# Four graph layers in one pipelined program: new orders for every engine's list

## The chip, the cores and the metric

One core of a Trainium2 chip runs the program alone. The metric is the device time of one execution in microseconds; the time of a kernel is the median of several executions. The profile is of one further execution, taken by the hardware profiler.

## What is computed

128 graphs of 128 nodes with 256 features each (x: 128 x 128 x 256, float32) share one adjacency matrix. Each of four layers normalises, applies a ReLU, runs a graph operator and adds the result to x:

```python
h = jnp.maximum(_layernorm(x, axis=-1), 0.0)
x = x + _L0_gnn_ref(h, adj, L0_gnn_W, L0_gnn_b)      # linear parts, aggregated over neighbours
h = jnp.maximum(_layernorm(x, axis=-1), 0.0)
x = x + _L1_gnn_ref(h, adj, L1_gnn_W, L1_gnn_a_src, L1_gnn_a_dst)   # masked attention, logits e_src + e_dst
h = jnp.maximum(_layernorm(x, axis=-1), 0.0)
x = x + _L2_gnn_ref(h, adj, L2_gnn_W, L2_gnn_a)      # the same kind, 128 wide, [out, h] joined
h = jnp.maximum(_layernorm(x, axis=-1), 0.0)
x = x + _L3_gnn_ref(h, adj, L3_gnn_Wq, ...)          # attention of 8 heads of 32
```

## The kernel before, in words

Two graphs are one pair, and 64 pairs go through the program. The work on a pair is cut into some 90 operations, each bound to one engine and known by a name. TensorE (PE) has: h0t to h3t (transposes of the normalised rows of layers 0 to 3), m0, m1 (layer 0's projections of the two graphs), s0 (its aggregation), wh0_mm, wh1_mm (layer 1's projections), e1t, e2t (transposes of the exponentials), x2_mm, x3_mm (attention of layers 1 and 2), hh_mm (layer 2's projection), qt_mm, kt_mm, v_mm, scores, pt0 to pt3 (transposed probabilities), ot_mm (attention) and x4_mm of layer 3. The wide projections are done as three products of rounded parts (a high and a low part of each operand; L901 to L903). ScalarE (ACT) rounds and copies what lies in PSUM (h0t_hi, mj_hi0, mj_hi1, wh0, wh1, ht2, hh, at1, at2, v, p3t_0 to p3t_3, ot_hi) and takes exponentials (exp1, exp2, exp3_0 to exp3_3). VectorE (DVE) has statistics, low parts, masks and maxima, sums and reciprocals. GpSimd (POOL) normalises (y0 to y3), adds biases (r0, r3), scales probabilities (p3_0 to p3_3) and gathers dst1 and dst2. SyncE (SP) issues transfers.

The logits of layers 1 and 2 need a column of values as a row on all partitions. For the 55 pairs in the middle this goes through DRAM: dst1 (or dst2) is gathered by GpSimd when the copy wh1 (or hh) is there, `write_row` (L251) writes 1 KB, `spread_row` (L257) reads it back on 128 partitions into db, and z1 (or z2) on ScalarE (L764) adds it. For the first four and the last five pairs TensorE spreads it (d1, d2).

Every engine runs its own list in order, and semaphores alone connect the lists. A list is a function `step(t)`, called for each t; it names the engine's operations in a fixed order, and the table `LAG` says which pair each one takes in step t (pair t - LAG). One turn of TensorE's list, in which every operation comes once for some pair, is a step below. The table `BANKS` gives each product one of the eight PSUM banks, the operation that begins its use and those that free it; `bank_free` (L219) finds the former user of a bank in TensorE's order and waits for what frees it. So the order of the lists decides both how long something has to wait for its turn and which banks are shared by whom. SP's list is in order too: a `spread_row` holds SP until the row's write has landed, a `load` until y0 and r0 of the pair two before have read the buffer, a `store` until x4 is made.

Ahead of the steps come 20 products that do nothing but run TensorE, the transposed adjacency, and once, at its turn, `multiply_weights` (products), which needs the weights of layers 1 and 2 and wo from DRAM.

```python
def due(t, operation):
    return 0 <= t - LAG[operation] < NP

def passed(eng, name, p, back=0):
    if p - back >= 0:
        eng.wait_ge(S[name], p + 1 - back)
```

Of the kernel before, what the change touches and what calls it, by code (L numbers as in the profile page):

```python
# [14 lines left out]
D = 256  # L15
DC = D // P
G = 2
F1 = 128
# [10 lines left out]
LAG = {  # L29
# [16 lines left out]
    "x4b": (6, "x4_mm", ('x4',)),  # L46
    "prep": (4, "products", ('w1_split',)),
    "m1": (0, "m1", ('mj_lo1', 't0_1')),
    "qt": (1, "qt_mm", ('qt',)),
    "m0": (5, "m0", ('mj_lo0', 't0_0')),  # L50
    "kt": (6, "kt_mm", ('kt',)),
    "at2": (2, "e2t", ('at2',)),
    "d1": (4, "d1", ('z1',)),
    "pt0": (0, "pt0", ('p3t_0',)),
    "h2t": (1, "h2t", ('ht2',)),
    "pt2": (3, "pt2", ('p3t_2',)),
    "x3b": (2, "x3_mm", ('x3',)),
    "pt3": (4, "pt3", ('p3t_3',)),
    "hh": (6, "hh_mm", ('hh',)),
# [5 lines left out]
    "prepa": (0, "adj_spread", ('adj_rows',)),  # L65
    "ot": (4, "ot_mm", ('ot_lo',)),
    "at1": (6, "e1t", ('at1',)),
    "pt1": (3, "pt1", ('p3t_1',)),
    "h0t": (2, "h0t", ('h0t_lo',)),
    "x2b": (6, "x2_mm", ('x2',)),  # L70
    "wh0": (5, "wh0_mm", ('wh0',)),
    "wh1": (1, "wh1_mm", ('wh1',)),
    "v": (2, "v_mm", ('v',)),
    "h3t": (5, "h3t", ('h3t_lo',)),
    "d2": (4, "d2", ('z2',)),
    "x1b": (3, "s0", ('x1',)),
# [9 lines left out]
def gnn_kernel(nc, x, adj, w0t, bias0, w1, w1t, a1, w2, w2t, a2, wqt, bq, wkt, bk, wvt, bv, wot, bo, out):  # L86
# [7 lines left out]
    with ExitStack() as ctx:  # L94
# [140 lines left out]
        def _(sp):  # L235
# [23 lines left out]
            def step(t):  # L259
                if due(t, "row_in1") and not at_an_end(t - LAG["row_in1"]):  # L260
                    spread_row(1, t - LAG["row_in1"])
                if due(t, "row_out2") and not at_an_end(t - LAG["row_out2"]):
                    write_row(2, t - LAG["row_out2"])
                if due(t, "row_in2") and not at_an_end(t - LAG["row_in2"]):
                    spread_row(2, t - LAG["row_in2"])
                if due(t, "load") and t - LAG["load"] >= 2:
                    load(t - LAG["load"])
                if due(t, "row_out1") and not at_an_end(t - LAG["row_out1"]):
                    write_row(1, t - LAG["row_out1"])
                if due(t, "store"):  # L270
                    store(t - LAG["store"])
# [18 lines left out]
        def _(pool):  # L290
# [82 lines left out]
            def step(t):  # L373
                if due(t, "y3"):
                    normalise(3, x3, t - LAG["y3"])
                if due(t, "r0"):
                    biased_x0(t - LAG["r0"])
                if due(t, "dst1") and not at_an_end(t - LAG["dst1"]):
                    gather_dst(1, wh, "wh", last_of("wh0", "wh1"), D + 1, t - LAG["dst1"])
                if t == LAG["w3_low1"]:  # L380
                    low_w3(1)
                if t == LAG["w3_low3"]:
                    low_w3(3)
                if due(t, "veps0") and t > LAG["veps0"]:
                    shifted_variance(0, t - LAG["veps0"])
                if due(t, "nm0") and t > LAG["nm0"]:
                    negative_mean(0, "y0", t - LAG["nm0"])
                if due(t, "p3_0"):
                    normalise_p3(0, t - LAG["p3_0"])
                if due(t, "rstd0") and t > LAG["rstd0"]:  # L390
                    inverse_deviation(0, t - LAG["rstd0"])
                if due(t, "p3_3"):
                    normalise_p3(3, t - LAG["p3_3"])
# [4 lines left out]
                if t == LAG["deg_b_made"]:  # L398
                    prepare_deg_b()
# [4 lines left out]
                if t == LAG["w3_low2"]:  # L404
                    low_w3(2)
                if due(t, "veps1"):
                    shifted_variance(1, t - LAG["veps1"])
                if due(t, "r3"):
                    biased_x3(t - LAG["r3"])
# [4 lines left out]
                if due(t, "y1"):  # L414
                    normalise(1, x1, t - LAG["y1"])
                if due(t, "x3_tail"):
                    x3_tail(t - LAG["x3_tail"])
                if due(t, "p3_2"):
                    normalise_p3(2, t - LAG["p3_2"])
                if due(t, "p3_1"):  # L420
                    normalise_p3(1, t - LAG["p3_1"])
                if due(t, "y0") and t > LAG["y0"]:
                    normalise(0, x0, t - LAG["y0"])
                if due(t, "dst2") and not at_an_end(t - LAG["dst2"]):
                    gather_dst(2, hh, "hh", "hh", F1 + 1, t - LAG["dst2"])
                if due(t, "veps3"):
                    shifted_variance(3, t - LAG["veps3"])
                if due(t, "nm3"):
                    negative_mean(3, "y3", t - LAG["nm3"])
                if t == LAG["w3_low0"]:  # L430
                    low_w3(0)
                if due(t, "rstd3"):
                    inverse_deviation(3, t - LAG["rstd3"])
                if due(t, "rsum1"):
                    clear_empty_rows(t - LAG["rsum1"])
# [11 lines left out]
        def _(dve):  # L447
# [155 lines left out]
            def step(t):  # L603
                if due(t, "qt"):
                    add_bias("qt", qt, bq_sb, float(DH) ** -0.5, t - LAG["qt"])
                if due(t, "t0_1"):
                    add_own(1, t - LAG["t0_1"])
                if due(t, "rsum2"):
                    inverse_sum(2, "rsum2", "x3", t - LAG["rsum2"])
                if due(t, "stats0") and t > LAG["stats0"]:  # L610
                    stats_of(0, x0, t - LAG["stats0"])
                if due(t, "mj_lo0"):
                    low_mj(0, t - LAG["mj_lo0"])
                if due(t, "rsum3_1"):
                    inverse_sum3(1, t - LAG["rsum3_1"])
                if due(t, "rsum3_2"):
                    inverse_sum3(2, t - LAG["rsum3_2"])
                if due(t, "kt"):
                    add_bias("kt", kt, bk_sb, 1.0, t - LAG["kt"])
                if due(t, "rsum3_0"):  # L620
                    inverse_sum3(0, t - LAG["rsum3_0"])
                if due(t, "nmax1"):
                    mask_logits(1, mask, t - LAG["nmax1"])
                if due(t, "x3"):
                    sum_x3(t - LAG["x3"])
                if due(t, "t0_0"):
                    add_own(0, t - LAG["t0_0"])
                if due(t, "stats3"):
                    stats_of(3, x3, t - LAG["stats3"])
                if due(t, "mv3"):  # L630
                    mean_and_variance(3, t - LAG["mv3"])
                if t == LAG["w0_low"]:
                    low_w0()
                if due(t, "rsum1_any"):
                    inverse_sum(1, "rsum1_any", "x2", t - LAG["rsum1_any"])
                if due(t, "h1t_lo"):
                    relu_transposed_low(1, ht1_r, last_of("wh0_mm", "wh1_mm"), t - LAG["h1t_lo"])
                if due(t, "nmax3_1"):
                    mask_scores(1, t - LAG["nmax3_1"])
# [498 lines left out]
```

## Time and profile before

| | |
|---|---|
| median of three executions | 1259.63 us (1258.14 to 1261.18) |
| profiled execution: its span | 1270.7 us (no time beside the span is given for it) |
| TensorE busy | 1244.1 us (98%) |
| weight loads of TensorE | 1143.5 us (90%) |
| VectorE busy | 1073.1 us (84%) |
| GpSimd busy | 1066.2 us (84%) |
| ScalarE busy | 1042.1 us (82%) |
| mean granted clock of TensorE | 0.993 |
| DMA | 53.59 MB, 42 GB/s in the mean |

The span runs from the first to the last instruction. TensorE's products are pipelined: a product's row in a timeline is longer than the distance to the next one's start, so its time in the list is read from start to start. "Idle before" in square brackets is how long the engine had nothing to run, with what ended it.

### The profile page before, as it was taken

What the parts mean: (1) busy time and instruction counts of PE and PEld (TensorE: products, weight loads), DVE (VectorE), ACT (ScalarE), POOL (GpSimd) and SP (SyncE); (2) the same over time, 40 slices, a digit from 0 to 9 for tenths busy, and PEclk for the clock granted to TensorE, in tenths of its full rate; (3) what the DMA queues carried; (4) which work ended last, traced back from release to release, by engine and by line L of the source; (5) the groups of instructions that cost most, each with busy time, mean ns of one, the idle gap of its engine ahead of it and who ended that gap; (6) DMA issues with size and microseconds to landing.
All of it is one profiled execution on the core that took longest, in us unless ns stands there. A gap on an engine that the chain in (4) does not pass through costs nothing. (4 is left out here: it accounts for less than half of the span.)

```text
span 1270.7 us, 43666 instructions
## 1 busy us (share of the span) xinstructions
PE 1244.1 (98%) x12253; PEld 1143.5 (90%) x12253; DVE 1073.1 (84%) x5137; ACT 1042.1 (82%) x3911; POOL 1066.2 (84%) x1914
## 2 busy tenths in 40 slices
PE   8899999999999999999999999999999999999997
PEld 6789999999999999999899999899999989999986
DVE  5788888888988888888888888888988888888883
ACT  3578888888888888888788888788888888898996
POOL 6879888888888888888788888889888888887773
PEclk8999999999999999999999999999999999999998
DMA  4011221222222321221211222322222312211000
GB/s 127 26 23 22 52 43 36 52 36 43 52 39 40 52 45 35 51 47 32 52 32 47 48 35 48 48 34 50 48 36 47 48 31 52 48 27 31 19 19 34
DMA packets 70604, 53.59 MB, mean 42 GB/s; under 512 B 20704, under 2 KB 70368, under 8 KB 70368
## 3 DMA queue, kind: packets, MB, share of 16 engines
q1 hardware_dynamic: 67888, 49.09, 20.0%
q8 instruction: 104, 1.70, 0.7%
q14 instruction: 132, 1.08, 0.6%
q10 hardware_dynamic: 2480, 1.71, 0.5%
HBM read 33.89 MB, written 16.89 MB: 40 GB/s over the span
## 5 line engine op out<-in xcount | busy, mean ns | idle before, releaser
L795 ACT ACTIVATE exps<-masked,nmax 128x128 f32<-128x128 f32 x1024 | 397.5, 398 | 0.0
L335 POOL TENSOR_SCALAR y<-x,nm,rstd 128x256 f32<-128x256 f32 x512 | 281.0, 557 | 23.4 <-issue 21.8
L364 POOL TENSOR_TENSOR probs<-exps,rsum 128x512 f32<-128x512 f32 x256 | 263.5, 1041 | 10.4 <-PE bank L1019 5.6
L577 DVE CUSTOM_DVE_ANT_0 masked<-bank,mask 128x128 f32<-128x128 f32 x1024 | 227.8, 284 | 2.9 <-PE bank L1011 2.8
L795 ACT ACTIVATION_READ_ACCUMULATOR exps<-masked,nmax 128x1 f32 x1024 | 202.3, 198 | 0.0
L486 DVE BATCH_NORM_STATS2 stats<-x 128x6 f32<-128x256 f32 x512 | 190.8, 414 | 8.7 <-DMA x<-in_x 7.2
L901 PE MATMUL bank<-w_hi,ht_hi 128*128 128x512 f32 (+1 forms) x512 | 187.7, 367 | 2.1 <-DVE ht_lo L524 2.1
L327 POOL TENSOR_TENSOR rstd<-veps,power 128x2 f32<-128x2 f32 x256 | 182.8, 714 | 0.1
L524 DVE SCALAR_TENSOR_TENSOR ht_lo<-bank,ht_hi 128x512 fp32r<-128x512 f32 x192 | 131.0, 682 | 57.1 <-ACT ht_hi L726 56.8
L903 PE MATMUL bank<-w_hi,ht_lo 128*128 128x512 f32 (+1 forms) x512 | 175.6, 343 | 0.0
L902 PE MATMUL bank<-w_lo,ht_hi 128*128 128x512 f32 (+1 forms) x512 | 175.3, 342 | 0.0
L726 ACT ACTIVATE ht_hi<-bank 128x512 fp32r<-128x512 f32 x192 | 115.8, 603 | 71.3 <-PE bank L911 66.0
L911 PE MATMUL bank<-ident,y 128*128 128x128 f32 x1024 | 156.3, 275 | 5.0 <-POOL y L335 3.2
L1019 PE MATMUL bank<-ident,probs 128*128 128x128 f32 x1024 | 153.2, 273 | 0.6 <-DVE t L509 0.6
L803 ACT ACTIVATE probs3t<-bank 128x512 f32<-128x512 f32 x256 | 137.9, 595 | 3.4 <-PE bank L1019 3.4
L732 ACT ACTIVATE mj_hi<-bank 128x256 fp32r<-128x256 f32 x128 | 49.2, 384 | 103.0 <-PE bank L903 95.7
L911 PEld LDWEIGHTS bank<-ident,y 128*128 128x128 f32 x1024 | 116.2, 141 | 16.4 <-issue 6.4
L1019 PEld LDWEIGHTS bank<-ident,probs 128*128 128x128 f32 x1024 | 119.9, 141 | 2.0 <-issue 2.0
L903 PEld LDWEIGHTS bank<-w_hi,ht_lo 128*128 128x128 f32 x512 | 97.7, 191 | 12.1
L901 PEld LDWEIGHTS bank<-w_hi,ht_hi 128*128 128x128 f32 x512 | 97.8, 191 | 10.7 <-DVE ht_lo L524 2.6
L902 PEld LDWEIGHTS bank<-w_lo,ht_hi 128*128 128x128 f32 x512 | 97.5, 190 | 8.6
L311 POOL TENSOR_SCALAR veps<-mv 128x2 f32<-128x2 f32 x256 | 59.2, 231 | 52.2 <-DVE mv L495 31.5
(122 smaller groups left out, 3737.5 us busy)
## 6 DMA issues: line engine op xcount, KB each, us to landing
x<-in_x SPq DMA_DIRECT2D x64, 256.0 KB, 5.0
out<-x SPq DMA_DIRECT2D x64, 256.0 KB, 6.2
db<-rows SPq DMA_DIRECT2D x110, 128.0 KB, 4.1
rows<-dst SPq DMA_DIRECT2D x110, 1.0 KB, 4.1
probs<-in_w0t ACTq DMA_DIRECT2D x1, 256.0 KB, 5.6
probs<-in_w0t SPq DMA_DIRECT2D x1, 256.0 KB, 6.7
probs<-in_w1t ACTq DMA_DIRECT2D x1, 256.0 KB, 6.7
exps<-in_wot SPq DMA_DIRECT2D x1, 256.0 KB, 7.4
```

Source lines behind the costliest of these rows:

```text
L327: pool.tensor_tensor(rstd[i][:, b], veps[i][:, b], power[:], ALU.pow).then_inc(S[f"rstd{i}"], 1)
L335: last = pool.tensor_scalar(y[i][:, b, g], src[:, bx, g], nm[i][:, s, g:g + 1], rstd[i][:, s, g:g + 1], ALU.add, ALU.mult)
L364: pool.tensor_tensor(probs3[:, p % BUFFERS["probs3"], j], exps3[:, p % BUFFERS["exps3"], j], rsum3[:, s, j].unsqueeze(2).to_broadcast([P, ...
L486: last = dve.bn_stats(stats[i][:, b, g], src[:, bx, g])
L577: last = dve.tensor_tensor_reduce(masked3[:, b, j, i], bank_of(f"sc{j}")[:, i * P:(i + 1) * P], mask[:], scale=-1.0, scalar=-MASKED, op0=A ...
L795: last = act.activation(exps3[:, b, j, i], masked3[:, p % BUFFERS["masked3"], j, i], ACT.Exp, bias=nmax3[:, s, j, i:i + 1], scale=-1.0, ac ...
L803: act.activation(probs3t[:, b, j].rearrange("p b n -> p (b n)"), bank_of(f"pt{j}")[:], ACT.Copy).then_inc(S[f"p3t_{j}"], 1)
L901: pe.matmul(out_ap, lhs[0], rhs[0], start=start, stop=False)
L902: pe.matmul(out_ap, lhs[0], rhs[1], start=False, stop=False)
L903: return pe.matmul(out_ap, lhs[1], rhs[0], start=False, stop=stop)
L911: last = pe.transpose(bank_of(f"h{i}t")[:, (c * G + g) * P:(c * G + g + 1) * P], y[i][:, b, g, c * P:(c + 1) * P], ident[:])
L1019: last = pe.transpose(bank_of(f"pt{j}")[:, i * P:(i + 1) * P], probs3[:, p % BUFFERS["probs3"], j, i], ident[:])
```

## The change

The operations, their instructions, their buffers and the transfers stay. What is new are the order of the operations in all five lists, the `LAG` of nearly every operation, and the banks of PSUM, a line of each here:

```diff
 LAG = {
-       "row_in1": 1, "row_out2": 2, "row_in2": 2, "load": -4, "row_out1": 0, "store": 7, "x4_mm": 7, "products": 0, "m1": -1, "qt_mm": 4, "m0": -1,
...
+       "adj_spread": -31, "h1t": 2, "scores": 6, "e1t": 3, "ot_mm": 8, "h0t": 0, "wh0_mm": 2, "x2_mm": 3, "wh1_mm": 2, "v_mm": 6, "pt1": 7,
...
 BANKS = {
...
-    "pt2": (3, "pt2", ('p3t_2',)),
...
+    "pt2": (1, "pt2", ('p3t_2',)),
...
     "sc0": (1, "scores", ('nmax3_0',)),
```

The numbers were drawn by a planner that assumes a time for each operation and transfer; for transfers it now assumes the upper tenth of their times. SP's list in full:

```diff
             def step(t):
+                if due(t, "row_out2") and not at_an_end(t - LAG["row_out2"]):
+                    write_row(2, t - LAG["row_out2"])
+                if due(t, "store"):
+                    store(t - LAG["store"])
+                if due(t, "row_in2") and not at_an_end(t - LAG["row_in2"]):
+                    spread_row(2, t - LAG["row_in2"])
+                if due(t, "row_out1") and not at_an_end(t - LAG["row_out1"]):
+                    write_row(1, t - LAG["row_out1"])
+                if due(t, "load") and t - LAG["load"] >= 2:
+                    load(t - LAG["load"])
                 if due(t, "row_in1") and not at_an_end(t - LAG["row_in1"]):
                     spread_row(1, t - LAG["row_in1"])
-                if due(t, "row_out2") and not at_an_end(t - LAG["row_out2"]):
-                    write_row(2, t - LAG["row_out2"])
-                if due(t, "row_in2") and not at_an_end(t - LAG["row_in2"]):
-                    spread_row(2, t - LAG["row_in2"])
-                if due(t, "load") and t - LAG["load"] >= 2:
-                    load(t - LAG["load"])
-                if due(t, "row_out1") and not at_an_end(t - LAG["row_out1"]):
-                    write_row(1, t - LAG["row_out1"])
-                if due(t, "store"):
-                    store(t - LAG["store"])
```

TensorE's list over one turn, from h1t on, by the names of the operations (before, then now):

```
before: h1t scores ot_mm e1t pt1 h0t x2_mm wh0_mm wh1_mm v_mm h3t s0 x4_mm m1 qt_mm m0 kt_mm e2t pt0 h2t pt2 x3_mm pt3 hh_mm
now:    h1t scores e1t ot_mm h0t wh0_mm x2_mm wh1_mm v_mm pt1 h3t s0 x4_mm m1 m0 qt_mm h2t kt_mm e2t pt0 hh_mm pt2 x3_mm pt3
```

GpSimd's list has p3_2, r0 and y0 directly behind dst1 now; `load` waits for the y0 that stands there. Three places of the built program follow. First SP's queue in the middle of the run (rows1 and rows2 are the DRAM rows of layers 1 and 2, db1 and db2 the spread ones), before:

```order
L251 DMA rows2<-dst2 128x2
L257 DMA db2<-rows2 128x256
L239 DMA x0<-in_x 128x2x256
L251 DMA rows1<-dst1 128x2
L244 DMA out<-x4 128x2x256
L257 DMA db1<-rows1 128x256
```

and now:

```order
L251 DMA rows2<-dst2 128x2
L244 DMA out<-x4 128x2x256
L257 DMA db2<-rows2 128x256
L251 DMA rows1<-dst1 128x2
L239 DMA x0<-in_x 128x2x256
L257 DMA db1<-rows1 128x256
```

The store of 256 KB has moved between the write and the spread of layer 2's row, the load between those of layer 1's.

ScalarE in the middle of the run, from z2 (L764 with db2) and mj_hi1 on; L764 with db1 is z1, L744 is ht2, L803 a p3t copy (bank0, bank3, bank4: p3t_0, p3t_2, p3t_3), L750 hh. Before:

```order
L764 ACTIVATE bank7<-db2,hh 128x128 x2
L732 ACTIVATE mj_hi<-bank0 128x256
L795 ACTIVATE exps3,ssum3<-masked3,nmax3 128x128 x4
L773 ACTIVATE ez2,ssum2<-z2,nmax2 128x128 x2
L732 ACTIVATE mj_hi<-bank5 128x256
L795 ACTIVATE exps3,ssum3<-masked3,nmax3 128x128 x4
L781 ACTIVATE at2<-bank2 128x256
L764 ACTIVATE bank7<-db1,wh 128x128 x2
L744 ACTIVATE ht2<-bank1 128x512
L803 ACTIVATE probs3t<-bank0 128x512
L803 ACTIVATE probs3t<-bank3 128x512
```

and now (bank5, bank3, bank1: p3t_1, p3t_0, p3t_2):

```order
L732 ACTIVATE mj_hi<-bank6 128x256
L795 ACTIVATE exps3,ssum3<-masked3,nmax3 128x128 x4
L803 ACTIVATE probs3t<-bank5 128x512
L773 ACTIVATE ez2,ssum2<-z2,nmax2 128x128 x2
L732 ACTIVATE mj_hi<-bank1 128x256
L744 ACTIVATE ht2<-bank3 128x512
L795 ACTIVATE exps3,ssum3<-masked3,nmax3 128x128 x4
L781 ACTIVATE at2<-bank6 128x256
L803 ACTIVATE probs3t<-bank3 128x512
L764 ACTIVATE bank7<-db1,wh 128x128 x2
L750 ACTIVATE hh<-bank2 128x260
L803 ACTIVATE probs3t<-bank1 128x512
```

z1 has moved behind ht2, p3t_1 and p3t_0, and the copy hh follows it directly.

TensorE at the start, from the transposes of the first or second pair (L911, h0t) on; L892 to L896 are `multiply_weights`, L930 is s0, L901 begins m1. Before, for the second pair:

```order
L911 MATMUL bank2<-ident,y0 128x128 x4
L930 MATMUL bank3<-mj_hi,aggr_r 128x512
L930 MATMUL bank3<-mj_lo,aggr_r 128x512
L892 MATMUL bank4<-a1_sb,probs3 128x2 x2
L894 MATMUL bank4<-a2_sb,w2t_sb 128x2
L896 MATMUL bank4<-exps3,bv_sb 128x256 x2
```

and now, for the first pair:

```order
L911 MATMUL bank6<-ident,y0 128x128 x4
L892 MATMUL bank5<-a1_sb,probs3 128x2 x2
L894 MATMUL bank5<-a2_sb,w2t_sb 128x2
L896 MATMUL bank5<-exps3,bv_sb 128x256 x2
L901 MATMUL bank6<-w0_hi,ht0_hi 128x512
```

The products of the weights, which stood behind the first aggregation, stand ahead of the first projection. (The pair of rows L892, L894 comes twice in either list.)

## Rows read from the trace of the kernel before

**Rows 1.** The page, its first line.

```profile
span 1270.7 us, 43666 instructions
```

**Rows 2.** Timeline of PE: the scores of four steps; start us, us, what.

```profile
123.96 1.17 PE L1011 MATMUL bank<-kt,qt 32*128 32x128 f32 x32
...
850.45 1.17 PE L1011 MATMUL bank<-kt,qt 32*128 32x128 f32 x32
...
869.33 1.17 PE L1011 MATMUL bank<-kt,qt 32*128 32x128 f32 x32
...
1175.51 1.17 PE L1011 MATMUL bank<-kt,qt 32*128 32x128 f32 x32
```

**Rows 3.** Waits: engine and line waited for; us in total, times, longest.

```profile
ACT bank L764 <- DMA db<-rows: 19.5, 27, 3.5
```

**Rows 4.** Chain that ended last, 1020 to 1047 us: start us, us, what.

```profile
1028.30 8.11 DMA rows<-dst
```

**Rows 5.** Timeline of SP's issues over one step; start us, us.

```profile
759.08 0.32 SPq L257 DMA_DIRECT2D db<-rows  x1
759.49 0.93 SPq L239 DMA_DIRECT2D x<-in_x  x1
761.29 0.32 SPq L251 DMA_DIRECT2D rows<-dst  x1
761.66 0.43 SPq L244 DMA_DIRECT2D out<-x  x1
766.76 0.32 SPq L257 DMA_DIRECT2D db<-rows  x1
```

**Rows 6.** Transfers: KB each, us to landing; then of tile rows.

```profile
x<-in_x SPq DMA_DIRECT2D x64, 256.0 KB, 5.0
...
w_sb<-in_w ACTq DMA_DIRECT2D x1, 128.0 KB, 8.2
...
DMA to landing us min/median/max: 2.6/4.1/8.1
```

**Rows 7.** Timeline of ACT over one step; start us, us, what [idle before].

```profile
611.19 0.39 ACT L732 ACTIVATE mj_hi<-bank 128x256 fp32r<-128x256 f32 x1 [1.38 <-PE bank L903]
...
616.10 0.67 ACT L764 ACTIVATE bank<-db,wh 128x128 f32<-128x128 f32 x2
...
617.19 1.55 ACT L803 ACTIVATE probs3t<-bank 128x512 f32<-128x512 f32 x3
...
619.39 0.39 ACT L750 ACTIVATE hh<-bank 128x260 f32<-128x260 f32 x1
```

**Rows 8.** Groups of GpSimd: us busy, mean ns of one.

```profile
L364 POOL TENSOR_TENSOR probs<-exps,rsum 128x512 f32<-128x512 f32 x256 | 263.5, 1041 | 10.4 <-PE bank L1019 5.6 <-DVE rsum L585 2.2 <-issue 0.3
...
L343 POOL TENSOR_TENSOR r<-x,deg_b 128x512 f32<-128x512 f32 x64 | 83.1, 1300 | 3.2 <-DVE t L509 3.1
...
L335 POOL TENSOR_SCALAR y<-x,nm,rstd 128x256 f32<-128x256 f32 x512 | 281.0, 557 | 23.4 <-issue 21.8 <-POOL rstd L327 0.9
```

**Rows 9.** Timeline of PE over the same step.

```profile
610.99 0.28 PE L901 MATMUL bank<-ht_hi,wq_hi 128*128 128x256 f32 x1
...
615.24 0.38 PE L966 MATMUL bank<-ident,ez 128*128 128x128 f32 x2
...
619.08 1.17 PE L1011 MATMUL bank<-kt,qt 32*128 32x128 f32 x32
...
621.19 0.44 PE L966 MATMUL bank<-ident,ez 128*128 128x128 f32 x2
```

**Rows 10.** Timeline of ACT's queue and of PE at the start.

```profile
5.34 0.59 ACTq L705 DMA_DIRECT2D w_sb<-in_w  x1
...
12.60 0.79 PE L901 MATMUL bank<-w_hi,ht_hi 128*128 128x512 f32 x1 [1.73 <-DVE ht_lo L524]
...
19.59 0.50 PE L892 MATMUL bank<-a_sb,probs 128*128 128x2 f32 x4
...
21.61 0.58 PE L901 MATMUL bank<-w_hi,ht_hi 128*128 128x512 f32 x1
```

More of the change, by code:

```diff
@@ L29 @@
 LAG = {
[12 rows of a table removed]
[12 rows of a table added]
 }
 BANKS = {
[L46 to L55, printed above, removed]
-    "pt2": (3, "pt2", ('p3t_2',)),
-    "x3b": (2, "x3_mm", ('x3',)),
-    "pt3": (4, "pt3", ('p3t_3',)),
-    "hh": (6, "hh_mm", ('hh',)),
+    "prepa": (0, "adj_spread", ('adj_rows',)),
     "h1t": (3, "h1t", ('h1t_lo',)),
@@ L64 @@
     "sc3": (0, "scores", ('nmax3_3',)),
-    "prepa": (0, "adj_spread", ('adj_rows',)),
+    "at1": (6, "e1t", ('at1',)),
     "ot": (4, "ot_mm", ('ot_lo',)),
[L67 to L74, printed above, removed]
-    "d2": (4, "d2", ('z2',)),
-    "x1b": (3, "s0", ('x1',)),
+    "h0t": (6, "h0t", ('h0t_lo',)),
+    "wh0": (3, "wh0_mm", ('wh0',)),
+    "x2b": (2, "x2_mm", ('x2',)),
+    "wh1": (5, "wh1_mm", ('wh1',)),
+    "v": (6, "v_mm", ('v',)),
+    "pt1": (5, "pt1", ('p3t_1',)),
+    "prep": (5, "products", ('w1_split',)),
+    "h3t": (3, "h3t", ('h3t_lo',)),
+    "x1b": (1, "s0", ('x1',)),
+    "d2": (4, "d2", ('z2',)),
+    "x4b": (2, "x4_mm", ('x4',)),
+    "m1": (6, "m1", ('mj_lo1', 't0_1')),
+    "m0": (1, "m0", ('mj_lo0', 't0_0')),
+    "qt": (4, "qt_mm", ('qt',)),
+    "h2t": (3, "h2t", ('ht2',)),
+    "kt": (5, "kt_mm", ('kt',)),
+    "at2": (6, "e2t", ('at2',)),
+    "d1": (0, "d1", ('z1',)),
+    "pt0": (3, "pt0", ('p3t_0',)),
+    "hh": (2, "hh_mm", ('hh',)),
+    "pt2": (1, "pt2", ('p3t_2',)),
+    "x3b": (6, "x3_mm", ('x3',)),
+    "pt3": (4, "pt3", ('p3t_3',)),
     "zz2": (7, "z2", ('nmax2',)),
@@ L373, in step @@
             def step(t):
+                if due(t, "p3_1"):
+                    normalise_p3(1, t - LAG["p3_1"])
+                if due(t, "y1"):
+                    normalise(1, x1, t - LAG["y1"])
+                if due(t, "dst2") and not at_an_end(t - LAG["dst2"]):
+                    gather_dst(2, hh, "hh", "hh", F1 + 1, t - LAG["dst2"])
+                if due(t, "p3_0"):
+                    normalise_p3(0, t - LAG["p3_0"])
+                if t == LAG["w3_low2"]:
+                    low_w3(2)
@@ L376, in step @@
+                if due(t, "dst1") and not at_an_end(t - LAG["dst1"]):
+                    gather_dst(1, wh, "wh", last_of("wh0", "wh1"), D + 1, t - LAG["dst1"])
+                if due(t, "p3_2"):
+                    normalise_p3(2, t - LAG["p3_2"])
                 if due(t, "r0"):
                     biased_x0(t - LAG["r0"])
[L378 to L391, printed above, removed]
@@ L603, in step @@
             def step(t):
[L604 to L613, printed above, removed]
+                if t == LAG["adj_rows"]:
+                    prepare_rows()
@@ L1046, in step @@
             def step(t):
+                if due(t, "h1t"):
+                    transpose_y(1, t - LAG["h1t"])
+                if due(t, "scores"):
+                    scores(t - LAG["scores"])
+                if due(t, "e1t"):
+                    transpose_exp(1, t - LAG["e1t"])
+                if due(t, "ot_mm"):
+                    attend3(t - LAG["ot_mm"])
+                if due(t, "h0t"):
+                    transpose_y(0, t - LAG["h0t"])
+                if due(t, "wh0_mm"):
+                    project1(0, t - LAG["wh0_mm"])
+                if due(t, "x2_mm"):
+                    attend(1, wh, "wh", D, t - LAG["x2_mm"])
+                if due(t, "wh1_mm"):
+                    project1(1, t - LAG["wh1_mm"])
+                if due(t, "v_mm"):
+                    project_v(t - LAG["v_mm"])
+                if due(t, "pt1"):
+                    transpose_p3(1, t - LAG["pt1"])
+                if t == LAG["products"]:
+                    multiply_weights()
+                if due(t, "h3t"):
+                    transpose_y(3, t - LAG["h3t"])
+                if due(t, "s0"):
+                    aggregate(t - LAG["s0"])
+                if due(t, "d2") and at_an_end(t - LAG["d2"]):
+                    spread_dst(2, hh, "hh", "hh", F1 + 1, t - LAG["d2"])
                 if due(t, "x4_mm"):
                     project4(t - LAG["x4_mm"])
-                if t == LAG["products"]:
-                    multiply_weights()
                 if due(t, "m1"):
                     project0(1, t - LAG["m1"])
+                if due(t, "m0"):
+                    project0(0, t - LAG["m0"])
                 if due(t, "qt_mm"):
                     project_transposed("qt", wq_r, t - LAG["qt_mm"])
-                if due(t, "m0"):
-                    project0(0, t - LAG["m0"])
+                if due(t, "h2t"):
+                    transpose_y(2, t - LAG["h2t"])
                 if due(t, "kt_mm"):
```

276 lines of the change are left out of this document (128 added, 148 removed), and 22 rows, old and new, of the table LAG.

## The prediction

> **What bounds the kernel now.** I read the page first. The execution lasts 1270.7 us [rows 1]. Then the TensorE timeline, at the rows of the score products, which come once in a step. From the step of pair 3 to that of pair 58 they start at 123.96 and 1175.51 [rows 2]: 55 steps of 19.12 us in the mean. The shortest of them, 850.45 to 869.33, took 18.88 us [rows 2], in which TensorE pauses nowhere. So a steady step is bounded by TensorE's own list, and 55 x 0.24 = 13.2 us are lost in waits. The rest of the span, some 219 us, is filling and draining.
>
> Who causes the 13.2 us is read in two views. In the waits, ScalarE waited 27 times for the spread row of logits (db), 19.5 us in all, once 3.5 us [rows 3]. The chain that ended last runs, at 1028.30, through one write of such a row of 8.11 us [rows 4], where the median transfer of this kind takes 4.1 and the quickest 2.6 [rows 6]. The list of ScalarE gives a row about the median, so a late row holds z1, and behind z1 stands ht2, for which hh_mm waits on TensorE. That is the loss that lists with later places for z1 and z2 can take away.
>
> **The change, part by part.** No instruction is added or removed; the sums below go by places.
>
> *z1 and z2 on ScalarE.* Between the rounding mj_hi1, which waits for TensorE's m1, and z1 there now stand three more copies of 512 columns (p3t_1, ht2, p3t_0). Three such copies take 1.55 us with the last one's end, about 1.5 to the next start [rows 7]; on TensorE pt1, four transposes, is now between wh1_mm and m1 (two take 0.38 with their end [rows 9]; I estimate 0.4 for four between starts). z1 has 1.5 + 0.4 = 1.9 us more for its row. The copy hh, from which the second row is gathered, started 8.20 us after mj_hi1 (611.19 and 619.39 [rows 7]); now it follows z1, that is 4.91 + 1.5 + 0.67 = 7.1 after it (4.91 from 611.19 to 616.10, z1 itself 0.67 [rows 7]), 1.1 us earlier. Its reader z2 stays before mj_hi1, which idled 1.38 us [rows 7]: a reserve that stays.
>
> *The queue of SP.* The store of 256 KB moves from behind the first row's write to behind the second's, and the load from behind the second spread to ahead of the first. In the rows, the first write, with the load 1.8 us ahead of it and the store 0.37 behind, landed after 766.76 - 761.29 = 5.47 us (SP issues the spread when it lands) [rows 5]; the quickest took 2.6 [rows 6]. So the store's neighbourhood costs 0 to 2.9 us, and the second row pays it now: it has 1.38 + 1.1 - 2.9 = -0.4 us in hand at the worst, 2.5 at the best, and I reckon with the middle. The first row's write is relieved by as much. But the load now waits on SP for y0: behind dst1 GpSimd does p3_2, r0 and y0, 1.04 + 1.30 + 2 x 0.56 = 3.5 us [rows 8], and the spread is issued only after. A spread and a load 0.41 us apart are both down within 0.41 + 5.0 = 5.4 us of the first issue [rows 5, 6]; in the other order I take the same 5.4, so the first row is down 3.5 + 5.4 = 8.9 us after dst1, against 5.47 + 4.1 = 9.6 now. z1's margin is 1.9 + 0.7 = 2.6 us.
> The Trainium skill, DMA: Bandwidth & Descriptors, Queues, rings and completion order, speaks against this order: on each DMA engine the descriptors of one queue are consumed in ring order, so a small transfer stands in line behind a big one issued before it, and not behind one issued after. No run here has shown a spread right behind a load. By that rule the store would cost the second row nothing, and the worst bound, which is rival A's time below, would fall away. As a sum from rows, a spread strictly behind a load has 5.0 - 2.6 = 2.4 us of streaming ahead of it and lands 3.5 + 2.4 + 4.1 = 10.0 us after dst1, 0.4 later than now; z1's margin would be 1.5 us, still enough.
>
> So most late rows are covered. I leave a quarter of the loss, 0.06 us a step, for the rarest ones (the 8.11 us write is 4.0 over the median, more than any margin here).
>
> *TensorE's list.* The same tasks, other neighbours. Transposes that follow the tiled products (scores, attention) cost more: the two of e1t last 0.44 there, the two of e2t after kt_mm 0.38 [rows 9]. Before, only ot_mm was followed by transposes; now scores and ot_mm both are (e1t between them): +0.06 us a step. Fewer or more seams between rounded and plain products cost from nothing to as much again; I take nothing. A steady step becomes 18.88 + 0.06 + 0.06 = 19.00: 55 x (19.00 - 19.12) = **-6.6 us**.
>
> *The start.* The weight products stood behind the first aggregation, 19.59 to 21.61, without a wait [rows 10]. Now they stand right behind the first transposes, ahead of m1(0), which starts at 12.60 [rows 10]. They need the second-layer weights: issued at 5.34 [rows 10], landing after 8.2 [rows 6], 13.5. With their 2.0 us m1(0) starts at about 15.6, 3.0 late. The 2.0 saved behind the aggregation don't help, since the first normalisation of layer 1 waits for the aggregation, not for TensorE. Bounds 0 (the start absorbs it) and 4; I take **+3.0 us**. What else hides it: nothing, it is a chain.
>
> *The drain.* Behind the last scores both lists have the same tasks in nearly the same order: 0, +-2 us.
>
> Sum: 1270.7 - 6.6 + 3.0 = 1267.1 on the profiled execution. The runs' median is 1259.63, 11 us under the profiled span; if the profiler itself makes rows late, part of the 6.6 isn't there to win. I take 0.7 off the gain for it: 1259.63 - 2.9 = **1256.7 us**. A measurement of this kernel tells 0.2%, 2.5 us, from no change, so this is close to the edge.
>
> **The rivals.**
> *A, slower: ScalarE's run closes on TensorE.* scores needs the bank that p3t_2 empties (now bank 1, shared by pt2 and sc0). In both lists the same eleven tasks stand between m1's end and scores: 610.99 to 619.08, 8.09 us [rows 9]. ScalarE starts 0.20 after m1's end (611.19). Up to the first copy of probs3t it needed 617.19 - 611.19 = 6.00 us; now three such copies, 1.55, and hh, 0.39, stand between there and the end of p3t_2 [rows 7]: 0.20 + 6.00 + 1.55 + 0.39 = 8.14, 0.05 over, if nothing overlaps. But hh overlaps with the copy behind it (three of them fit in 1.55), and the pause of the second rounding goes, as m0 now follows m1 directly; I count on 0.1 to 0.3 us in hand. It decides where hand-overs add over that. 0.2 us over costs 55 x 0.2 = 11 us: 1256.7 + 11 = 1268. For it: so thin a margin in every step. Against it: every figure in it is from a run without waits. A second row late by 0.4 us at the median, the worst bound above, goes into the same run and gives the same time.
> *B, no difference.* The profiled waits are partly the profiler's, or the start costs its 4 us and the drain 1 more: -6 + 5, 1259 us.
> *C, faster than forecast.* The start absorbs the 3 us: 1259.6 - 6.5 = 1253.
> *D, the lists don't give the rows more time*, since ScalarE arrives at z1 early and only idles longer. Then 13 us stay lost and the start is paid: 1263. The 1.9 us are TensorE and ScalarE work that can't be left out, so I give it little.
>
> **Chances.** The sum as worked out 0.43 (1254.5 to 1259, of which 0.28 under 1257.1), C 0.15, B 0.17, A 0.20, D 0.05. Faster by over 0.2%: 0.28 + 0.15 = 0.43. Slower (over 1262.1): A and D, 0.25, and 0.01 of B: 0.26. Within: 0.31. The range leaves out the upper half of A and a little of C: 1250 to 1268.
>
> **What would show it.** In the profile after: scores-to-scores steps of 18.9 to 19.0 in the middle with few over 19.2; ScalarE's wait for db well under 19.5 us; m1(0) at about 15.6; two kinds of transposes of 0.44. Wrong if every step is 19.1 or longer with TensorE idle before scores (A), or if db waits stay as long while SP's spread lands later than 9.6 us after dst1 (the queue's order was mispriced).

## The result, and the profile after

The changed kernel takes **1273.15 us** in the median of four executions (1271.22 to 1274.44); the kernel before, in executions on the same chip, 1259.53 (1258.14 to 1261.18). The ratio is 1.0101 with a 95% interval of 1.0084 to 1.0119: 1% slower, clear of the 0.2% that can be told from no change. The forecast was 1256.7 with a range of 1250 to 1268.

The profile ahead of the prediction, with its span of 1270.7 us [rows 1], is that of an execution some 11 us longer than those that were timed. So the change is read here against a second trace of the same kernel, taken of an execution of 1258.21 us ("before, run again", the first experiment). The changed kernel's trace below is of an execution of 1272.32 us.

The pages' first line and the row of TensorE's granted clock in 40 slices, of the changed kernel:

```profile
span 1270.5 us, 43657 instructions
...
PEclk8999999999999999999999999999999999999998
```

and of the kernel before, run again:

```profile
span 1256.4 us, 43666 instructions
...
PEclk9999999999999999999999999999999999999999
```

The two spans are 14.1 us apart. The score products of pair 3 and of pair 58 in the timeline of TensorE (start us, us, what) cut them in three, for the changed kernel

```profile
129.72 1.17 PE L1011 MATMUL bank<-kt,qt 32*128 32x128 f32 x32
...
1173.91 1.17 PE L1011 MATMUL bank<-kt,qt 32*128 32x128 f32 x32
```

and for the kernel before, run again:

```profile
120.32 1.17 PE L1011 MATMUL bank<-kt,qt 32*128 32x128 f32 x32
...
1162.01 1.17 PE L1011 MATMUL bank<-kt,qt 32*128 32x128 f32 x32
```

- **The fill**, up to pair 3: 129.72 against 120.32, **+9.4 us**.
- **The 55 steady steps**: 1044.19 against 1041.69, 18.985 against 18.940 a step, **+2.5 us**. Against the trace that the prediction was made from (1051.55 [rows 2]) the same steps are 7.4 us shorter. In the changed kernel's trace and in the second one of the kernel before, TensorE has no wait in these steps.
- **The drain**: 96.6 against 94.4 to the end of the span, **+2.2 us**.

The steady part does what the lists were drawn for. Of ScalarE's waits (us in total, times, longest) these are the longest of the changed kernel; in all of its answer there is no wait for db, where [rows 3] had 19.5 us:

```profile
ACT mj_hi L732 <- PE bank L903: 137.7, 67, 7.5
ACT wh L738 <- PE bank L903: 47.5, 65, 1.4
ACT at L781 <- PE bank L966: 12.7, 52, 1.1
```

But in the kernel before, run again, there was next to nothing to take away:

```profile
ACT bank L764 <- DMA db<-rows: 2.4, 5, 0.8
```

The fill shows two losses, the clock and waits. The same 807 products lie ahead of the scores of pair 3 in both kernels. The clock falls at the very start, in TensorE's timeline of the changed kernel (in brackets the idle time before, and what ended it):

```profile
11.14 0.66 PE L911 MATMUL bank<-ident,y 128*128 128x128 f32 x4 [1.86 <-POOL y L335]
13.54 0.58 PE L892 MATMUL bank<-a_sb,probs 128*128 128x2 f32 x4 [1.74 <-DMA w_sb<-in_w]
...
15.25 2.05 PE L896 MATMUL bank<-exps,bv_sb 128*128 128x256 f32 x4
16.74 0.99 PE L901 MATMUL bank<-w_hi,ht_hi 128*128 128x512 f32 x1
...
18.38 0.63 PE L901 MATMUL bank<-w_hi,ht_hi 128*128 128x512 f32 x1
18.81 0.63 PE L902 MATMUL bank<-w_lo,ht_hi 128*128 128x512 f32 x1
```

and of the kernel before, run again:

```profile
10.13 0.66 PE L911 MATMUL bank<-ident,y 128*128 128x128 f32 x4 [0.89 <-POOL y L335]
12.53 0.49 PE L901 MATMUL bank<-w_hi,ht_hi 128*128 128x512 f32 x1 [1.74 <-DVE ht_lo L524]
12.86 0.40 PE L902 MATMUL bank<-w_lo,ht_hi 128*128 128x512 f32 x1
13.09 0.40 PE L903 MATMUL bank<-w_hi,ht_lo 128*128 128x512 f32 x1
```

A product of 512 columns starts 0.43 us after the one ahead of it in the first (18.81 - 18.38) and 0.23 in the second (13.09 - 12.86). The clock tells why. By stretches (us, PE busy with the number of instructions, granted clock, DMA share, GB/s), the changed kernel:

```profile
0.00:14.00 14.00, 8.85 (x50) 1.00 0.78 229
14.00:25.00 11.00, 9.77 (x36) 0.69 0.16 49
25.00:52.00 27.00, 19.90 (x112) 1.00 0.11 31
...
1240.00:1270.00 30.00, 20.93 (x227) 0.83 0.09 29
```

and the kernel before, run again:

```profile
14.00:25.00 11.00, 9.01 (x49) 1.00 0.17 49
25.00:52.00 27.00, 23.93 (x138) 1.00 0.11 31
...
1240.00:1270.00 30.00, 8.66 (x104) 0.91 0.05 18
```

After waits of 1.86 and 1.74 us with 0.66 us of work between them, TensorE ran 6.8 us at 0.50, the lower of its two levels (1.2 GHz), and did half as much in them. The same happens in the drain, in both kernels.

The kernel before is close to the same fall. In the trace ahead of the prediction its clock stood at 0.50 from 11.9 to 18.8 us and from 35.8 to 39.2; there the waits around the first transposes are those of the second trace (0.89 and 1.73 us), with one more of 1.03 at 7.65. These 10.2 us at half the speed, a loss of some 5, cover the 3.6 us by which its scores of pair 3 are later than in the second trace. Its stretches:

```profile
0.00:14.00 14.00, 8.80 (x48) 0.93 0.79 228
14.00:25.00 11.00, 10.66 (x45) 0.78 0.16 50
25.00:52.00 27.00, 23.32 (x128) 0.94 0.11 31
```

The wait of 1.86 us, against 0.89, is for GpSimd, which takes twice as long for y0 of the first pair. Beside it VectorE makes the low part of layer 0's weights (w_lo), which its new list has earlier. The changed kernel:

```profile
8.97 2.12 POOL L335 TENSOR_SCALAR y<-x,nm,rstd 128x256 f32<-128x256 f32 x2
9.43 1.23 DVE L460 TENSOR_TENSOR w_lo<-probs,w_hi 128x1024 fp32r<-128x1024 f32 x1 [0.49 <-ACT w_hi L712]
```

and the kernel before, run again:

```profile
8.98 1.09 POOL L335 TENSOR_SCALAR y<-x,nm,rstd 128x256 f32<-128x256 f32 x2
10.38 1.36 DVE L460 TENSOR_TENSOR w_lo<-probs,w_hi 128x1024 fp32r<-128x1024 f32 x1
```

No run took this back: the second half of y0 lasts 1.58 to 1.62 us in all eight traces of the changed lists, and 0.55 or 0.56 in all seven with VectorE's list of before.

The second loss is waits. TensorE's from 16 to 125 us (us in total, times, longest), changed kernel:

```profile
PE bank L911 <- POOL y L335: 4.7, 7, 1.5
PE bank L911 <- ACT at L781: 3.0, 5, 0.7
PE bank L930 <- DVE t L509: 1.2, 1, 1.2
PE bank L966 <- ACT ez L773: 1.2, 2, 0.6
PE bank L901 <- DVE ht_lo L524: 1.1, 1, 1.1
```

and the kernel before, run again:

```profile
PE bank L911 <- POOL y L335: 3.8, 5, 1.6
PE bank L950 <- ACT ht L744: 1.5, 4, 0.8
PE bank L911 <- DVE nmax L577: 1.1, 2, 0.9
```

All rows of these two answers add up to 12.1 and 7.0 us; with the waits ahead of 16 us (1.86 + 1.74 against 0.89 + 1.74) the changed kernel waits some 6.1 us more until pair 3, 1.0 of them for y0. The rest of the 9.4, 3.3 us, is about the half of the 6.8 us at the low clock.

### The profile page after: what moved, and what is told of

It reads as the page before. It is cut to its first block and busy times, and to the rows that moved or that the text cites. A ratio compares the mean times of both kernels' runs of the same rounds, so it can differ in the third digit from the quotient of the medians.

```text
span 1270.5 us, 43657 instructions
## 1 busy us (share of the span) xinstructions
PE 1243.1 (98%) x12253; PEld 1141.9 (90%) x12253; DVE 1069.5 (84%) x5137; ACT 1031.9 (81%) x3911; POOL 1060.1 (83%) x1914
## 5 line engine op out<-in xcount | busy, mean ns | idle before, releaser
L795 ACT ACTIVATION_READ_ACCUMULATOR exps<-masked,nmax 128x1 f32 x1024 | 197.0, 192 | 0.0
L901 PE MATMUL bank<-w_hi,ht_hi 128*128 128x512 f32 (+1 forms) x512 | 192.8, 377 | 1.2 <-DVE ht_lo L524 1.1
L911 PE MATMUL bank<-ident,y 128*128 128x128 f32 x1024 | 158.3, 277 | 9.7 <-POOL y L335 6.6
L803 ACT ACTIVATE probs3t<-bank 128x512 f32<-128x512 f32 x256 | 149.7, 587 | 5.6 <-PE bank L1019 5.6
L911 PEld LDWEIGHTS bank<-ident,y 128*128 128x128 f32 x1024 | 113.3, 141 | 27.0 <-issue 15.1
L726 ACT ACTIVATE ht_hi<-bank 128x512 fp32r<-128x512 f32 x192 | 112.5, 586 | 9.6 <-PE bank L911 9.3
L901 PEld LDWEIGHTS bank<-w_hi,ht_hi 128*128 128x128 f32 x512 | 97.4, 190 | 14.0 <-DVE ht_lo L524 1.6
L773 ACT ACTIVATE ez<-z,nmax 128x128 f32<-128x128 f32 x256 | 100.2, 394 | 3.3 <-DVE nmax L534 3.2
```

What stands on the lines that cost most here:

```text
L795: last = act.activation(exps3[:, b, j, i], masked3[:, p % BUFFERS["masked3"], j, i], ACT.Exp, bias=nmax3[:, s, j, i:i + 1], scale=-1.0, ac ...
L803: act.activation(probs3t[:, b, j].rearrange("p b n -> p (b n)"), bank_of(f"pt{j}")[:], ACT.Copy).then_inc(S[f"p3t_{j}"], 1)
L901: pe.matmul(out_ap, lhs[0], rhs[0], start=start, stop=False)
L911: last = pe.transpose(bank_of(f"h{i}t")[:, (c * G + g) * P:(c * G + g + 1) * P], y[i][:, b, g, c * P:(c + 1) * P], ident[:])
```

## The experiments

### Before, run again

No edit. 

> The kernel before, unchanged, to have a trace of one of its timed executions. Theory 1 (late rows are rare in a timed execution): span about 1258 us, the 55 steps between the scores of pair 3 and of pair 58 take about 18.9 us each (1040 us instead of 1051.55), ScalarE waits for db well under 19.5 us in all, while the scores of pair 3 start where they did, at about 124 us. Theory 2 (the 11 us that the shown profile is longer than the runs lie in the start and the drain): the steps stay at 19.1 us and the scores of pair 3 start before 119 us.

Measured: 1258.79 us (1257.5 to 1260.6), span 1256.4. Steps of 18.940, ScalarE's waits for db 2.4 us: theory 1 for the steps. The fill is 3.6 us shorter too (120.32 against 123.96), which neither theory had; the first trace's clock is behind that, as shown above. The first trace's 14.3 us over this one are 9.9 in the steps, 3.6 in the fill and 0.8 behind. **Of the 13 us of waits that the forecast counted on, 9.9 were those of one long execution.** The others aren't there to win either: where TensorE never waits, a step is 0.05 us over the shortest in the mean (18.940 against 18.89). Three more traces of kernels below with ScalarE's and SP's lists of before (weight products early, e1t first, idle products) have 0.6 to 2.9 us of waits for db, not 19.5.

### The start: products and clock

Weight products back behind the first aggregation (changed kernel):

```diff
-"products": 0, ... "w1_split": 1    # ahead of h3t, s0, m1 and m0 in the step
+"products": 1, ... "w1_split": 2    # behind s0, in the list and in BANKS
```

> The changed kernel with the weight products put back behind the first aggregation (one step later, their bank's task and the split on VectorE with them). Theory 1 (the start costs what the trace shows, m1 of pair 0 at 16.74 instead of 12.60): 4 us of the start come back, at most the 5.8 by which the scores of pair 3 are late; 1267 to 1269 us. Theory 2 (the start is absorbed by the fill behind it): under 1.5 us come back, 1272 us or more.

Measured: 1269.94 us (1267.84 to 1272.78), 3.2 back. m1 of pair 0 starts at 13.42 (12.53 in the kernel before, run again; the slow y0 is left), but its trace shows the clock at 0.50 at other places, from 13 to 16 and from 37 to 40 us; the scores of pair 3 start at 128.48, only 1.2 earlier. Nearer to theory 1, and short of it.

The mirror, products ahead of the first m1 in the kernel before:

```diff
-"products": 0, ... "w1_split": 0
+"products": -1, ... "w1_split": -1  # ahead of m1
```

> The kernel before with the weight products ahead of the first m1 and nothing else changed: the mirror of the last one. Theory 1: 3.0 to 4.2 us slower, 1262.5 to 1264 us, and m1 of pair 0 at about 16. Theory 2: within 1.5 us of before.

Measured: 1266.07 us, ratio 1.0041 (1.0026 to 1.0057), more than theory 1 said. Its six executions go with the clock: 1262.2 and 1262.4 us at a mean granted clock of 0.996, where the kernel before takes 1259.5 (so the move alone costs 3 us), and 1265.4 to 1267.2 at 0.991 to 0.993. In the trace m1 starts at 17.64, and the clock stands at 0.50 from 14 to 20 us and twice more up to 45.

Idle products in the changed kernel's first two waits:

```diff
                     transpose_y(0, t - LAG["h0t"])
+                if t == LAG["h0t"]:
+                    idle_products(6)
...
             spread_adjacency()
-            idle_products(6)
+            idle_products(12)
```

> The changed kernel with six idle products more in each of the two waits of TensorE at the start (1.86 us before the first h0t, 1.74 us between it and the weight products), some 1.5 us of work each, so within the wait. Theory 1 (the clock makes half of the loss at the start: it falls to 0.50 from 14.3 to 21.1 us in the trace of the change and not at all in that of the kernel before run again): the granted clock stays 1.00 up to 24 us, the products take 2.0 us instead of 3.2, m1 and m0 of pair 0 1.4 each instead of 2.9 and 2.9, and 2.5 to 3.5 us come back: about 1270 us. Theory 2 (the fill waits for GpSimd and VectorE, and TensorE's speed there is hidden): under 1 us.

Measured: 1270.07 us (1268.51 to 1271.82), 3.1 back. The products of pair 0 run at full speed, m1 starts at 15.72 (from 16.74) and the second h0t at 18.90 (from 21.80). The clock then fell later, behind the next wait of 1.7 us: 0.74 from 20 to 24 and 0.83 from 24 to 28 us. Theory 1 in the time, though the clock didn't hold to 24 us.

### The seam of the transposes

```diff
-                scores, ot_mm, e1t            # TensorE's list and BANKS, kernel before
+                scores, e1t, ot_mm
```

> The kernel before with e1t put between scores and ot_mm, as in the change, on TensorE and in the list of banks: one more place where transposes follow tiled products, so two transposes of 0.44 instead of 0.38 somewhere in each step. Theory 1 (the seam costs): the floor of a step goes from 18.88 to 18.94 and the whole 3 to 4 us up, 1263 us. Theory 2 (the change's other floor of 18.93 comes from other neighbours): the floor stays within 0.02 of 18.88 and the time within 1.5 us of before.

Measured: 1261.49 us, ratio 1.0017 (1.0007 to 1.0027), at a mean granted clock of 0.993 to 0.997. e1t takes 0.37 from its start to the next one's instead of 0.27. Shortest, median and mean step are 18.945, 18.947 and 18.973; in the kernel before, run again, 18.89, 18.932 and 18.940; in the changed kernel 18.926, 18.947 and 18.985. The shortest step is theory 1's, the time is less than its 3 to 4 us. **So that one pair of neighbours costs 0.015 us in the median step, some 1 us in 55.** In these three traces that is the whole difference of the medians; but other kernels here with the changed steady lists have medians up to 18.978, in one trace each, and then it is a third. The rest of the means is in a few longer steps, in which TensorE shows no wait either.

### The waits of the fill

In the steady step ot_mm stands between e1t and h0t and covers the copy at1 that empties their common bank 6. In the first steps ot_mm has not begun. Another bank there:

```diff
+            if task == "h0t" and p < 8:
+                return 0 if p < 6 else 4
             return BANKS[task][0]
```

> The changed kernel with h0t of pairs 0 to 5 in bank 0 and of pairs 6 and 7 in bank 4, all later ones in bank 6 as it is. Theory 1 (in the fill e1t and h0t follow each other directly, as ot_mm between them has not begun, and share bank 6, so h0t waits for the copy at1 in each step: 0.63 to 0.84 us five times): the waits between e1t and h0t go, 2.5 to 3.5 us, about 1270 us. Theory 2 (h0t waits for y0 of GpSimd there): the waits stay and so does the time, 1272 to 1274 us.

Measured: 1273.2 us (1272.72 to 1275.39), nothing back. The waits, 16 to 125 us:

```profile
PE bank L916 <- POOL y L340: 5.3, 7, 1.6
PE bank L906 <- DVE ht_lo L529: 2.7, 4, 1.1
PE bank L935 <- DVE t L514: 1.9, 1, 1.9
```

The 3.0 us for at1 are gone, as theory 1 said, and 1.6 of them are back at the next task: wh0_mm now waits for ht_lo (2.7 instead of 1.1), which VectorE makes of the transposes h1t a little ahead. The waits for y and t have 0.6 and 0.7 more, and the clock of this trace fell once more, from 39.8 to 43.2 us. Theory 2's time, theory 1's mechanism. So a further task between them, in the first eight steps alone:

```diff
+                if t < 8: x2_mm
                 wh0_mm
-                x2_mm
+                if t >= 8: x2_mm
```

> The last kernel with other banks for h0t, and in its first eight steps x2_mm ahead of wh0_mm, as in the kernel before. There the waits between e1t and h0t were gone, but wh0_mm waited 0.28 to 0.96 us for h1t_lo in five steps and the time stayed at 1273.2. Theory 1 (in the fill the tasks stand too near to those that they depend on, so a wait that is taken away comes back at the next task; one more task between takes up to 0.68 a step): 1.5 to 3 us come back, 1270 to 1271.7. Theory 2 (the steps of the fill are set by the chain over GpSimd and VectorE): within 1 us of 1273.2.

Measured: 1271.19 us (1269.98 to 1274.77). The medians have 2.0 back, theory 1's figure, but the intervals against the kernel before overlap (1.0074 to 1.0120, and 1.0097 to 1.0128 without the new order), so the gain isn't shown. The wait for ht_lo is 1.1 again.

### All repairs together, and the kernel before with idle products

> The changed kernel with the weight products put back behind the first aggregation, the other banks for h0t in the fill, and idle products in the waits at the start (6, 6 and 4) and at the end (10, 3, 4 and 5, before the last two ot_mm and x4_mm). Theory 1 (start, banks and clock are what was paid): the scores of pair 3 start at 121 to 123 us instead of 129.7, the drain is 2 us shorter; 1261 to 1263 us, the 2 to 3 us left over the kernel before being the steady step of 18.985 against 18.940. Theory 2 (the fill is late for reasons not found yet): 1265 us or more.

Measured: 1268.39 us (1266.98 to 1269.39). Scores of pair 3 at 127.49: theory 2's case, the fill was late for more than these. Its clock was 1.00 up to 25 us and 0.87 from 25 to 52. With the order of x2_mm and idle products ahead of the second h1t added:

> The last kernel with all four repairs (weight products late, other banks for h0t, idle products at the start and the end), and in its first eight steps x2_mm ahead of wh0_mm, and seven idle products more ahead of the second h1t and two ahead of the third wh-pair's bank, where TensorE idled 2.3 us and less just before its clock fell to 0.50 from about 35 to 41 us. Theory 1 (of the 7 us by which the scores of pair 3 were still late, 127.49 against 120.51, some 3 are that second fall of the clock and 2 the order of x2_mm): the granted clock stays 1.00 up to 52 us, the scores of pair 3 start at 122 to 123.5, and the time is 1263 to 1265 us. Theory 2 (the fill is late by a chain over GpSimd, VectorE and ScalarE, which TensorE's clock and order do not shorten): scores of pair 3 at 125 or later, 1266 us or more.

Measured: 1264.58 us (1264.27 to 1265.43), in theory 1's range; the scores of pair 3 start at 126.21, which is theory 2's figure, as the clock of the profiled execution fell once more (0.84 from 14 to 25). 8.6 of the 13.6 us have come back by these repairs. Against the kernel before with idle products (1257.2, next) 7.4 are left: some 2 in the steady steps, and a fill that is still 5.7 late (126.21 against 120.51). Of these 5.7, 1.7 are the clock's (3.4 us at half the speed) and 4.0 time in which TensorE waits or runs idle products, 1.0 of it for the slow y0. Which chain over the other engines holds the other 3 was not settled.

The idle products alone, in the kernel before:

```diff
+                if t == LAG["ot_mm"] + NP - 2:
+                    idle_products(10)
...
             spread_adjacency()
-            idle_products(6)
+            idle_products(9)
```

> The kernel before with idle products in the waits at its start (3, 6 and 4) and at its end (10, 3, 4 and 5). Theory 1 (the clock falls in the drain, 1250.1 to 1253.0 at 0.50, and in some executions at the start): 1.5 us at the end and up to 2 at the start, median 1256 to 1257.5 us, and mean granted clock 0.999 or over in every execution. Theory 2 (the drain is a chain of other engines and the clock hardly counts): within 0.8 us of before.

Measured: **1257.2 us** (1256.81 to 1258.77), ratio 0.9984 (0.9976 to 0.9993): theory 1, but for two executions at a clock of 0.998, and the fastest of all kernels here. Its stretches at the end, and those of the kernel before, run again:

```profile
1240.00:1255.00 15.00, 11.36 (x138) 1.00 0.11 37
```

```profile
1240.00:1255.00 15.00, 8.66 (x104) 0.89 0.07 25
```

### The transfers

One more load of 256 KB a step, which nothing reads, ahead of the first row's write, in both kernels:

```diff
                 if due(t, "row_out1") and not at_an_end(...):
+                    load_more(t - LAG["row_out1"])
                     write_row(1, t - LAG["row_out1"])
```

> The kernel before with one more load of 256 KB a step, into a tile that nothing reads, issued by SP right ahead of the write of the first row (55 of them); the output is the same. It makes that write late. Theory 1 (the change buys tolerance: before holds 1.18 us between the landing of the first row and z1 in the median, the change 3.53): the first write takes 1 to 3 us longer, so z1 waits in most steps, up to 2 us each: 10 to 100 us slower than before. Theory 2 (transfers of a queue hardly slow each other): under 3 us.

Measured: 1268.15 us, ratio 1.0071 (1.0046 to 1.0097), 9 us slower; ScalarE waits for db:

```profile
ACT bank L774 <- DMA db<-rows: 17.4, 35, 1.1
```

> The changed kernel with the same additional load in the same place. Theory 1: the 3.53 us of margin take the delay up, within 3 us of the changed kernel, 1272 to 1276 us, and so the changed kernel is faster than the kernel before with the same load. Theory 2 (the change's shorter row write comes only of its place in the queue, and a load ahead of it takes that away): over 5 us slower than the change.

Measured: 1273.73 us (1270.51 to 1274.43), no wait for db, and 0.6 us from the changed kernel's 1273.15. Theory 1 in each of the two, a little under its 10 us in the first; but the last clause of its expectation was wrong: the changed kernel is still the slower one of the pair, by 5.6 us. The tolerance is real and costs more than even this delay.

SP's new order alone, in the kernel before:

```diff
-row_in1, row_out2, row_in2, load, row_out1, store
+row_out2, store, row_in2, row_out1, load, row_in1
```

> The kernel before with the changed order of SP alone (store behind the second row's write, load behind the first row's write, the spread of the first row in the same step), all else as before. Theory 1 (the queue's order sets the length of the row writes: the first write landed after 4.82 us in the median in the kernel before run again, with the load 1.8 us ahead and the store 0.37 behind, and after 2.85 us in the change): the first write lands after about 2.9 us, z1 no longer waits, and the second write takes longer by up to 1 us; the time stays within 1.5 us of before, as only 2.4 us of waiting for db are left there. Theory 2 (the other lists made the rows faster, for instance by when the data engines are busy): the first write stays at 4.5 to 5 us.

Measured: 1267.96 us, ratio 1.0065 (1.0043 to 1.0087): neither theory. The first write landed after 4.29 us in the median, not 2.9, and ScalarE waited more than in any other kernel:

```profile
ACT bank L764 <- DMA db<-rows: 41.0, 33, 3.8
```

All of it is z2: the second row's spread, right behind the store, landed after 4.47 us in the median and up to 8.6. So in the kernel before, the order of SP alone doesn't help. In the changed kernel the load waits for y0, and goes out after the first write has landed. SP's timeline there:

```profile
610.44 0.32 SPq L251 DMA_DIRECT2D rows<-dst  x1
613.76 0.38 SPq L239 DMA_DIRECT2D x<-in_x  x1
614.31 1.12 SPq L257 DMA_DIRECT2D db<-rows  x1
```

So nothing is issued behind the write until it has landed: 2.85 us in the median, against 4.82 in the kernel before, run again, where a load is 2.0 us ahead of it and a store 0.37 behind. ScalarE's rows of the same step, z2, mj_hi1 and z1 (L764 is z, by what it reads):

```profile
612.58 0.67 ACT L764 ACTIVATE bank<-db,hh 128x128 f32<-128x128 f32 x2
615.35 0.38 ACT L732 ACTIVATE mj_hi<-bank 128x256 fp32r<-128x256 f32 x1 [2.10 <-PE bank L903]
...
621.45 0.69 ACT L764 ACTIVATE bank<-db,wh 128x128 f32<-128x128 f32 x2
```

With the median landing of a first row's spread (3.67) it is down at 614.31 + 3.67 = 617.98, and z1 starts 3.5 us later.

## Why the prediction was wrong

**What failed first: the allowance.** "... if the profiler itself makes rows late, part of the 6.6 isn't there to win. I take 0.7 off the gain for it." None of the 6.6 was there to win. The text had both numbers, 11 us by which the profiled span was above the median and 13.2 us of steady waits, and gave the link between them 0.7 us; the second trace shows 9.9 of the longer execution's 14.3 us in these very steps. The other 3 came of taking the shortest step, 18.88, for what every step takes without waits. With steps of 18.940 to start from, the term is 55 x (19.00 - 18.94) = +3.3 instead of -6.6; it measured +2.5.

**The steady step came out as forecast, in part by luck.** Forecast 19.00, measured 18.985. The seam was priced at 0.06 and measured 0.06 in the shortest step, 0.015 in the median one. The other 0.06 was for late rows, and there were none: it stands where the steps are over the shortest without any wait. z1's margin was to grow by 2.6 us; between the landing of the first row and z1 the median went from 1.18 to 3.53, by 2.35. z2, "-0.4 to 2.5 in hand", has 1.43 in the median and never waits. The first row was to land 8.9 us after dst1; it takes 7.47 (8.25 in the kernel before, run again), since the load's wait, booked as a cost, keeps the load from behind the write. The sum's 4.1 for a spread was the median of writes and spreads together; a first row's spread takes 3.32 in the kernel before, run again, and 3.67 in the changed one.

**The rule of the rings.** The prediction weighed what the Trainium skill says in DMA: Bandwidth & Descriptors, Queues, rings and completion order (on each DMA engine descriptors are consumed in ring order), and drew from it that the store behind the second row's write would cost it nothing. The trace comes near to that: SP issues the spread when the write has landed, and does so 3.13 us after the write in the median of the changed kernel, with the store 0.37 us behind the write, and 2.88 after it in the kernel before, run again, with nothing behind. That is 0.25 us, not the 2.9 kept as the worst bound. A first row's write took 4.29 with a load 0.41 us behind and 2.85 with none, but a spread was still in flight in both, issued 1.9 us ahead in the one and 3.5 in the other, so these runs don't separate what stands ahead from what stands behind. The spread behind the load was down after 3.67 us, where the rule's sum had 2.4 + 4.1; but that load itself landed in 2.83, not 5.0, and so left little to stand behind: whether a spread stands in line behind a load, as the rule would have it, isn't shown.

**The start was under-priced.** m1 of pair 0 was to start at 15.6, 3.0 late, bounds 0 to 4, "a chain". The products started at 13.54, as reckoned (13.5), but ran 3.2 us instead of 2.0, mostly at half the clock, so m1 started at 16.74; and the 3.0 was not all, since the fill behind it lost more. Measured: +9.4. Three terms were missing. The clock in the fill: the trace ahead of the prediction has a mean granted clock of 0.993 and a first slice of 8 tenths on its page, and neither was asked where it comes from; the row at 12.60 that the text starts from lasts 0.79 us there [rows 10], at the low clock, and 0.49 in the second trace. The other engines' lists at the start: y0 beside w_lo, 1.0 us. And the lists in the fill: the prediction checked the new neighbours in the steady step alone, where each wait has its cover, and not in the first eight steps, where tasks that cover, ot_mm for one, do not run yet.

**The drain** was taken as 0, within 2; it is +2.2, with 10.2 us of it at half the clock instead of 3.4. The three terms as measured, +2.5, +9.4 and +2.2, are the 14.1 us between the spans.

**The rivals.** A had the sign (1268) with the wrong place: TensorE doesn't wait before scores (h1t takes 0.55 to the start of scores, as against 0.53). D, "the start is paid" and the rows give nothing, was nearest in what happened, with 1263 and 0.05, and still 10 us short; its reason was another one, as the lists do give the rows time and no row was late.

## What to carry to other kernels

Where a profiled execution is longer than the timed ones by about the waits that a change is to remove, first take a second trace: the waits may belong to that execution alone. A list drawn for the steady step has to be walked through the fill as well, task by task, with those left out that have not begun. And a wait of TensorE can have two prices: its own length, and half the speed for what follows it.

## What the runs showed of the hardware

The granted clock was not expected to matter in a kernel whose TensorE is 98% busy. In executions of the kernel before it goes with the time: mean granted clock 0.998 or 0.999 with 1257.5 to 1258.2 us, 0.996 or 0.997 with 1259.4 to 1260.6, in the ten executions of before, run again. In the changed kernel it is 0.992 to 0.994 in all four. Each fall to the 1.2 GHz level in these traces has waits of TensorE shortly ahead of it, mostly one to three of 0.4 to 2.9 us with short stretches of work between; at 20.5 us in the changed kernel with all repairs it is a single one of 1.04 us. What decides isn't shown: three traces with the first transposes of before between waits of 0.89 and 1.73 or 1.74 us keep the clock, and one with 0.18 us more of waiting at 7.56 ("one more load" in the kernel before) loses it at 13.5 us. With idle products in the waits the clock of the kernel before is 0.998 to 1.000 in all eleven executions, and 2.4 us are gained in the median for 35 matrix products whose result nothing reads.

GpSimd's work beside VectorE's w_lo takes longer in every trace: the second half of y0 some 1.6 us instead of 0.55 with the changed lists, the first half of r0 2.07 instead of 1.27 with VectorE's list of before.
